# Two FFN blocks' rows: three quarters reloaded a block early, the last quarter written on chip

**Trace summary.** How to read it: one execution, slowest core, us unless ns; L and a number is a source line. 1 busy time by engine, 2 the same in 40 slices (tenths; PEclk the granted TensorE clock), 3 DMA queues, 4 the chain that set the end, 5 groups by cost and what they waited for, 6 DMA issues and landing times.

```text
span 1075.7 us, 13315 instructions
## 1 busy us (share of the span) xinstructions
PE 973.8 (91%) x4480; PEld 472.2 (44%) x4480; DVE 590.9 (55%) x1376; ACT 410.5 (38%) x618; POOL 170.4 (16%) x151
## 2 busy tenths in 40 slices
PE   5869669967888989999898899999999999999998
PEld 5534336423333434444444444444444444444443
DVE  5599995875689873334877876322222332222212
ACT  2365764458654632225543531222222321222200
POOL 3111202003456540111201200110000001000000
PEclk9989887988998989999999999999999999999999
DMA  8658353270100011234235214222000112000011
GB/s 291 219 165 215 79 175 89 60 223 2 38 20 30 20 73 55 79 108 118 40 117 156 39 40 157 79 69 88 0 0 0 51 45 102 0 0 0 0 40 40
DMA packets 33737, 83.90 MB, mean 78 GB/s; under 512 B 2976, under 2 KB 2976, under 8 KB 30368
## 3 DMA queue, kind: packets, MB, share of 16 engines
q1 hardware_dynamic: 32544, 75.00, 21.4%
q0 software_dynamic: 1152, 8.39, 4.2%
HBM read 64.50 MB, written 18.87 MB: 78 GB/s over the span
## 4 chain that ended last, share of the span: by engine, by line
PE 69%; DVE 15%; ACT 6%; issue 6%; DMA 2%; SPq 1%; POOL 1%; ACTq 0%; DVEq 0%
PE ps L1089 32%; PE ps L1102 21%; PE ps L1056 7%; PE ps L1078 4%; PE ps L1044 2%; DVE R L802 2%; ACT R L531 2%; PE ps L1115 2%; ACT w_all L522 1%; DVE hid L780 1%; DMA w_all<-wmod_dram 1%; DVE hd L811 1%; PE ps L1068 1%; DMA hid<-idx_dram 1%; DVE xa L791 1%
## 5 line engine op out<-in xcount | busy, mean ns | idle before, releaser
L1089 PE MATMUL ps<-h,w_all 128*128 128x512 f16 x2112 | 468.3, 384 | 18.2 <-DVE hd L811 15.7
L1089 PEld LDWEIGHTS ps<-h,w_all 128*128 (+1 forms) x2112 | 208.0, 99 | 275.4 <-issue 21.1
L1102 PE MATMUL ps<-w_all,hid 128*128 128x512 f16 x1056 | 231.3, 381 | 2.3 <-DVE w_all L979 2.3
L811 DVE SCALAR_TENSOR_TENSOR hd<-ps,col,sg 128x512 f32<-128x512 f32 x88 | 65.9, 749 | 177.9 <-ACT sg L502 177.9
L1102 PEld LDWEIGHTS ps<-w_all,hid 128*128 128x128 f16 x1056 | 103.6, 98 | 127.2 <-DVE w_all L979 2.8
L502 ACT ACTIVATE sg<-ps,col 128x512 f32<-128x512 f32 x88 | 60.1, 683 | 209.0 <-PE ps L1089 208.6
L825 DVE SCALAR_TENSOR_TENSOR hd<-ps,col,gbB 128x512 f32<-128x512 f32 x32 | 24.0, 751 | 155.5 <-PE ps L1102 155.3
L407 POOL TENSOR_TENSOR h<-h,h 128x512 f16<-128x512 f32 x32 | 37.5, 1192 | 395.2 <-ACT h L487 395.2
L507 ACT ACTIVATE hid<-hd 128x512 f32 (+1 forms) x88 | 55.0, 628 | 105.6 <-DVE hd L811 105.6
L1078 PE MATMUL ps<-hid,w_all 128*128 128x512 f16 x352 | 88.6, 415 | 6.5 <-ACT w_all L522 6.5
L1056 PE MATMUL ps<-WQ,work 128*128 128x512 f16 x384 | 89.1, 395 | 4.0 <-DVE col L915 3.1
(11 more groups left out here) (102 smaller groups left out, 762.1 us busy)
## 6 DMA issues: line engine op xcount, KB each, us to landing
R<-x_dram SPq DMA_DIRECT2D x16, 1024.0 KB, 7.0
xa<-x_dram SPq DMA_DIRECT2D x15, 1024.0 KB, 6.4
hid<-idx_dram SPq DMA_DIRECT2D x44, 256.0 KB, 7.2
R<-bias_dram POOLq DMA_DIRECT2D x8, 1024.0 KB, 8.2
out_dram<-R SPq DMA_DIRECT2D x32, 256.0 KB, 2.2
x_dram<-R SPq DMA_DIRECT2D x7, 1024.0 KB, 5.1
w_all<-wmod_dram SPq DMA_DIRECT2D x6, 1024.0 KB, 15.2
h<-idx_dram SPq DMA_DIRECT2D x11, 256.0 KB, 2.6
```

The lines of the kernel that those rows point to most:

```text
L811: v.scalar_tensor_tensor(hd[:, s], bank(GU[2 * s + 1]), c_kappa, sg[:, s], ALU.mult, ALU.mult) \
L1089: ins = nc.tensor.matmul(bank(GU[2 * s + t]), W[wp][:, bass.ds(at, P)], h2[hp][:, s, k], start=(k == 0 and i == 0), stop=(k == K - 1 and i ...
L1102: ins = nc.tensor.matmul(bank(QY[par]), hid[hp][:, bass.ds(at, P)], W[wp][:, w_at:w_at + BLK], start=(j == 0 and i == 0), stop=(j == J - 1 ...
```

**Starting point.**

- time, median of three: 1074.4 us
- the profiled execution: time, span: 1077.47 us, 1075.7 us
- busy share of the span: PE, DVE, ACT, POOL: 91%, 55%, 38%, 16%
- TensorE clock granted, share of full speed: 0.955
- chain that ended last: PE, DVE, ACT, issue, DMA: 69%, 15%, 6%, 6%, 2%
- reload `xa<-x_dram`, `work<-x_dram` in the stretch 195 to 275 us, issue to landing: 7.9 us, 10.8 us

**Reference program.**

```python
mod = (silu(c) @ wmod).reshape(2, 6, 1, 512)
sa, ca, ga, sb, cb, gb = six parts; ga and gb kept at least 0.25 from zero
h = layernorm(x) * (1 + ca) + sa
q = relu(rope_rotate(h @ W_Q));  t = tanh(q + hh_b)
t = group_norm(t, 32 groups of 16) * gn_weight + gn_bias
x = x + ga * swapaxes(t, 1, 2).reshape(x.shape)
h = layernorm(x) * (1 + cb) + sb
w = lut[idx]                       # 16-entry table, for gate, up (1376 x 512) and down
x = x + gb * ((silu(h @ gate.T) * (h @ up.T)) @ down.T)
```

**Patch.**

- `xb` is a view of R[0]. The first three quarters of FFN block 0 go to `xa` and of block 1 to `xb`, issued after the bias store and ahead of the last attention block's stores. The last quarter is written straight to `xa` and `xb` by `residual`, and stored from there.
- The statistics of both blocks take chunk 15's and 16's masks into their reciprocal square root. ScalarE and TensorE take the two blocks earlier among the chunks, 15 and later behind them; the index loads of chunks 19 to 21 come after the stores.

```diff
--- before.py
+++ after.py
@@ -175,6 +175,8 @@
         bias_rows = [h2[b].rearrange("p s k n -> p (s k n)").bitcast(F32) for b in range(BATCH)]
 
 
+        xb = R[0].rearrange("p (a n) -> p a n", a=A)
+
         idx_sel = [h32[:, i].bitcast(I32) for i in range(2)]
         bit = [sq[:, i].bitcast(I32) for i in range(2)]
         mask = [xa[:, i].bitcast(I32) for i in range(3)]
@@ -195,7 +197,7 @@
         wq_in = sem("wq_in"); const_in = sem("const_in"); rope_in = sem("rope_in")
         mod_in = [sem(f"mod_in{s}") for s in range(6)]
         idx_in = [sem("idx_in0"), sem("idx_in1")]
-        x2_out = sem("x2_out"); x2_rest = sem("x2_rest"); y_out = [sem("y_out0"), sem("y_out1")]
+        x2_out = sem("x2_out"); x2_next = sem("x2_next"); x2_rest = sem("x2_rest"); y_out = [sem("y_out0"), sem("y_out1")]
         id_zero = sem("id_zero"); id_ready = sem("id_ready"); wq_all = sem("wq_all")
         dstep = sem("dstep")
         silu_c = sem("silu_c"); vec_mm = sem("vec_mm"); row_mm = sem("row_mm")
@@ -232,10 +234,17 @@
 
         @block.sync
         def _(sp):
-            def load_x(src, m, tile=xa):
-
-                reach(sp, xt_ready, K * m if tile is xa else 0)
-                sp.dma_start(tile[:], src).then_inc(x_in if tile is xa else x_in_h, 16)
+            def load_x(src, m):
+
+                reach(sp, xt_ready, K * m)
+                sp.dma_start(xa[:], src).then_inc(x_in, 16)
+
+            def load_early_rows():
+
+                sp.wait_ge(xt_ready, K * NB)
+                sp.wait_ge(x2_out, 16 * (NB - 1))
+                sp.dma_start(xa[:, 0:A - 1], x2_rows[0, 0][:, 0:A - 1]).then_inc(x_in, 16)
+                sp.dma_start(xb[:, 0:A - 1], x2_rows[0, 1][:, 0:A - 1]).then_inc(x_in_h, 16)
 
             def load_idx(w, par):
 
@@ -302,23 +311,24 @@
                     load_idx(w, w % 2)
                 if last:
                     store_bias(1)
+                    load_early_rows()
                 if not last:
                     sp.wait_ge(x2_ready, K * (q + 1))
                     sp.dma_start(x2_of_block(0, q), R[q % 2].rearrange("p (q n) -> p q n", q=A)).then_inc(x2_out, 16)
                 else:
                     for k in range(K):
                         sp.wait_ge(x2_ready, K * q + k + 1)
-                        sp.dma_start(x2_rows[0, k][:, q], R[q % 2][:, k * C:(k + 1) * C]) \
-                          .then_inc(x2_rest if k else x2_out, 16)
+                        src, done = ((xa[:, A - 1], x2_out), (xb[:, A - 1], x2_next))[k] if k < 2 else \
+                            (R[q % 2][:, k * C:(k + 1) * C], x2_rest)
+                        sp.dma_start(x2_rows[0, k][:, q], src).then_inc(done, 16)
+            for w in range(AHEAD * (NB + 1) - 1, SUMMED):
+                load_idx(w, w % 2)
             sp.wait_ge(x2_out, 16 * NB)
-            load_x(x2_rows[0, 0], LN_B[0])
-            load_idx(AHEAD * (NB + 1) - 1, 1)
-            sp.wait_ge(x2_rest, 16 * (K - 1))
-            load_x(x2_rows[0, 1], LN_B[1], H)
-            for w in range(AHEAD * (NB + 1), SUMMED):
-                load_idx(w, w % 2)
+            sp.wait_ge(x2_next, 16)
+            sp.wait_ge(x2_rest, 16 * (K - 2))
 
             sp.wait_ge(lo_ready, K * (LN_B[1] + 1))
+            sp.wait_ge(idx16_ready, SUMMED)
             for w in (SUMMED, SUMMED + 1):
                 load_idx(w, w % 2)
             with sp.Fori(SUMMED // 2 + 1, NCH // 2) as i:
@@ -437,6 +447,8 @@
             split_lo(LN_B[0], h2[0][:, 0], h2[1][:, 0])
             split_lo(LN_B[1], h2[0][:, 1], h2[1][:, 1])
 
+            pool.wait_ge(gt_ready, K * NB)
+            pool.wait_ge(x2_rest, 16 * (K - 2))
             some_pairs(SUMMED, SUMMED % 2)
             w = SUMMED
             for u in range(S * J):
@@ -572,10 +584,9 @@
                 else:
                     half_idx(w + 4, 0)
                 summed_out(w + 2, 0)
-                if last:
-                    half_idx(w + 5, 1)
-                summed_out(w + 3, 1)
-                half_idx(w + 6, 0)
+                if not last:
+                    summed_out(w + 3, 1)
+                    half_idx(w + 6, 0)
 
             with act.Fori(0, NB - 1) as q:
                 attn_block(q, False)
@@ -585,20 +596,25 @@
 
 
             w = AHEAD * NB
+            half_idx(w + 1, 1)
+            act.wait_ge(x2_out, 16 * NB)
+            norm(LN_B[0])
+            summed_out(w - 1, 1)
+            act.wait_ge(vec_ready, 2)
+            affine(LN_B[0], CB, SB, 0, h2[0][:, 0], lambda: None)
+            half_idx(w + 2, 0)
+            act.wait_ge(x2_next, 16)
+            norm(LN_B[1], xb)
             half_idx(w + 3, 1)
             summed_out(w, 0)
+            summed_out(w + 1, 1)
             half_idx(w + 4, 0)
-            summed_out(w + 1, 1)
+            affine(LN_B[1], CB, SB, 0, h2[0][:, 1], lambda: None)
             half_idx(w + 5, 1)
-            act.wait_ge(vec_ready, 2)
-            summed_out(w + 2, 0)
-            norm(LN_B[0])
-            affine(LN_B[0], CB, SB, 0, h2[0][:, 0], lambda: None)
-            norm(LN_B[1], H)
-            for h in range(2):
-                affine(LN_B[1], CB, SB, 0, h2[0][:, 1], lambda: None, halves=(h,))
-                summed_out(w + 3 + h, 1 - h)
-            summed_out(w + 5, 1)
+            for i in range(2, 6):
+                summed_out(w + i, i % 2)
+            act.wait_ge(gt_ready, K * NB)
+            act.wait_ge(x2_rest, 16 * (K - 2))
 
 
             silu(0, 0, 0)
@@ -689,7 +705,7 @@
                     steps.mark(ins)
                 steps.wait()
 
-            def stats(m, x_=xa):
+            def stats(m, x_=xa, masks_par=None):
 
                 if x_ is xa:
                     late = not isinstance(m, int) or m > LN_B[1]
@@ -705,7 +721,7 @@
                 step(ins)
                 reach(dve, xn_ready, m)
                 step(v.tensor_scalar(ls[:, 0], mv[:, :, 1], EPS, None, ALU.add))
-                rsqrt(ls[:, 0], ls[:, 1], ls[:, 2])
+                rsqrt(ls[:, 0], ls[:, 1], ls[:, 2], masks_par)
                 v.scalar_tensor_tensor(ls[:, 3], mv[:, :, 0], -1.0, ls[:, 2], ALU.mult, ALU.mult) \
                  .then_inc(ln_stats, 1)
 
@@ -757,13 +773,13 @@
                 v.tensor_tensor(Hg, Hg, gs[:, 3].unsqueeze(2).broadcast_to((P, A * GRP, GSZ)), ALU.mult) \
                  .then_inc(g_ready, 1)
 
-            def residual(n, r):
+            def residual(n, r, to=()):
 
                 dve.wait_ge(rows_added[r], 16 * (n // 2 + 1))
                 for k in range(K):
                     Rk = R[r][:, k * C:(k + 1) * C]
                     dve.wait_ge(gt_ready, K * n + k + 1)
-                    v.scalar_tensor_tensor(Rk, bank(TB[k % 2]), gnw[:, k:k + 1], Rk, ALU.mult, ALU.add) \
+                    v.scalar_tensor_tensor(to[k] if k < len(to) else Rk, bank(TB[k % 2]), gnw[:, k:k + 1], Rk, ALU.mult, ALU.add) \
                      .then_inc(x2_ready, 1)
 
             def masks(w, par):
@@ -945,23 +961,23 @@
                     masks(w + 4, 0)
                 if q == NB - 2:
                     scales_of_ffn()
-                residual(q, half)
                 if last:
-                    masks(w + 3, 1)
-                    masks(w + 4, 0)
+                    dve.wait_ge(xt_ready, K * NB)
+                    dve.wait_ge(x2_out, 16 * (NB - 1))
+                residual(q, half, (xa[:, A - 1], xb[:, A - 1]) if last else ())
 
             for q in range(NB):
                 attn_block(q, q % 2, q == NB - 1)
 
 
             w = AHEAD * NB
-            masks(w + 1, 1)
-            masks(w + 2, 0)
-            stats(LN_B[0])
-            masks(w + 3, 1)
-            stats(LN_B[1], H)
-            masks(w + 4, 0)
-            masks(w + 5, 1)
+            dve.wait_ge(x2_ready, K * NB)
+            masks_free(w - 1)
+            stats(LN_B[0], xa, 1)
+            masks_free(w)
+            stats(LN_B[1], xb, 0)
+            for i in range(1, 6):
+                masks(w + i, i % 2)
             for b in range(BATCH):
                 dve.wait_ge(row_mm, BATCH + b + 1)
                 step(gate_of(gbB[:, b], bank(QY[b]), hd[:, 0], hd[:, 1]))
@@ -1148,8 +1164,8 @@
                 sum_chunk(w + 2, 0)
                 if scales:
                     mod_vec((SB, CB))
-                sum_chunk(w + 3, 1)
                 if not last:
+                    sum_chunk(w + 3, 1)
                     transpose_g(q, q + 1)
 
             pe.wait_ge(row_ready, 1)
@@ -1159,13 +1175,13 @@
             pe.wait_ge(vec_ready, 2)
             attn_block(NB - 1, last=True)
             w = AHEAD * NB
-            for i in range(3):
+            sum_chunk(w - 1, 1)
+            transpose_x(LN_B[0], NB)
+            sum_chunk(w, 0)
+            sum_chunk(w + 1, 1)
+            transpose_x(LN_B[1], NB, xb)
+            for i in range(2, 6):
                 sum_chunk(w + i, i % 2)
-            transpose_x(LN_B[0], NB)
-            sum_chunk(w + 3, 1)
-            transpose_x(LN_B[1], NB, H)
-            sum_chunk(w + 4, 0)
```

(1 more changed line is left out.)

**Outcome.** The kernel now needs 0.64% more time.

The changed kernel takes 1081.58 us (median of 17 runs, 1076.9 to 1084.1), the kernel before 1073.26 us (17 runs, 1071.26 to 1078.56). The ratio over all runs is 1.0064, 95% interval 1.0050 to 1.0079: slower by 0.64%, or 6.9 us of 1073.3.

The account below looks back on a forecast made before the run. It took handoffs, with no engine full, to set the time between the first sample's last projection and the first FFN matmul. The end moved from about 271.1 to about 275, 4 us later; 1074.4 + 4 gave 1078 us, range 1071 to 1083.

Parts of the forecast that it names:

- The reload starts near 215.4, behind the bias store, and lands near 222; the masks end near 229.5.: Reload queued behind the bias store: start 5 us earlier, landing 222; statistics (2.47) and the rest with eight masks end near 229.5.
- ScalarE's next index pass and TensorE's next sum wait for the masks of chunk 15, woven into the statistics.: In block 0's statistics: index pass (1.15) and sum wait for masks ending near 229.5; before, done by about 225.
- About 1 us of waiting for the sum.: On ScalarE, after the first norm (2.94) and before an evacuation (2.40): about 1 us of waiting for TensorE's sum.
- The second affine starts near 255.: On ScalarE, the second block's affine starts near 255, after the passes added from 229.5.
- the sum over ScalarE's passes: From 229.5 to near 255: index passes 1.15 each, norms 2.94 and 2.83, waiting about 1, evacuations 2.40 each, first affine 6.8.
- From there to the first gate matmul about 20.3 us; the end at 275.: Behind the second affine's start: 2.8 until transposes are done, four sums of 3.9, evacuation 2.40; end 4 us later.
- The change takes the last quarter's trip through DRAM off the path.: Before the first FFN matmul: the last quarter's DRAM trip leaves the path; the early reload starts 5 us earlier.
- Everything after shifts along, so 1078.: Behind the first FFN matmul, everything moves by the same 4 us: 1074.4 + 4 gives 1078.
- within 0.5% of the kernel before: Whole kernel: time within 0.5% of before, chance 0.55; faster by over 0.5% 0.12, slower by over 0.5% 0.33.
- its base, 1074.4 from three runs: Whole kernel: the time before the change, 1074.4 us, to which the forecast added 4 us.

**Why the change made it slower, and what the prediction had right.**

The main cause: in the new order, VectorE's masks of table chunk 15 stand behind its wait for the reloaded rows, and ScalarE and TensorE need those masks to go on. In the changed kernel VectorE idles 9.27 us for the rows, TensorE 13.15 and ScalarE 10.74 us for the masks; the stretch from chunk 14's masks to the first gate matmul took 68.18 us, before 62.75. With those masks alone put back ahead of the wait, and so no longer woven into the statistics, it took 62.49 and the kernel 1077.13 us, ratio 1.0022 (0.9995 to 1.0049). So the stretch was won back whole. The kernel's median came down by 4.5 of 8.3 us; the interval of what is left reaches to no difference, and no run shows where it is lost. The run undoes the waiting and the weaving together: about 2.3 of its 5.7 us are the shorter statistics and an index pass that no longer stands ahead of the norm.

With the DMA part of the change alone and the old order, the stretch took 62.31 us and the kernel 1072.77 against 1073.26; with the new order alone, whole rows reloaded late, 70.56 and 1087.26 us. So the order loses, by the place of those masks, and the DMA part is neutral. That four sums now stand at the end is not the loss: they stood there too when the stretch was 62.49 us, and with one of them moved ahead of the second block's transposes it was 70.89, longer still. The Trainium skill's PSUM — Partial Sum Buffer, section "Engine vs sequencer instructions", says that the queues of ScalarE, VectorE and GpSimdE are strict FIFO; the trace agrees, since VectorE idled 9.27 us with eight masks behind the wait whose inputs were there: put ahead of it, they ran 6.3 us after chunk 14's began, and behind it 18.1 us.

Point by point. Times of the changed kernel are counted on the clock of the kernel before, 1.24 us later, as the stretch began at 207.21 us and before at 208.45:

- *The reload starts near 215.4, behind the bias store, and lands near 222; the masks end near 229.5.* The end held, at 229.8, but by misses that cancel. The reload was issued at 214.4, as the bias store's issue took 0.59 us and not 1.70; it took 8.8 us to land, where 6.6 were left for it, so the statistics start at 223.3; and from there to the last mask it took 6.5 us and not 7.5.
- *ScalarE's next index pass and TensorE's next sum wait for the masks of chunk 15, woven into the statistics.* Held, and it is the main cause. In the kernel before both were done at 221.5 and not at about 225; the sum does not use that figure.
- *About 1 us of waiting for the sum.* Too small: ScalarE stood 2.15 us for it, because that sum of 16 matmuls took 6.11 us, where the last sums were reckoned at 3.9.
- *The second affine starts near 255.* 255.6: the sum over ScalarE's passes held to 0.6 us, again by misses that cancel, as the first affine took 6.2 us where 6.8 were reckoned.
- *From there to the first gate matmul about 20.3 us; the end at 275.* 21.1 us, and 276.6: 5.4 us later and not 4. The terms written down (2.8, four times 3.9, 2.40) add up to 20.8 and not to 20.3; measured were 2.6, 16.00 at a mean granted clock of 0.87, and 2.40.
- *The change takes the last quarter's trip through DRAM off the path.* This step failed: the trip was not on the path, as the prediction's own rows had it. The norm of the kernel before came 15 us after the rows, behind ScalarE's passes and an index load, and the early reload alone moved the stretch by 0.44 us. The new order first put the reload on the path, and then the early rows gave back 2.4 us of it.
- *Everything after shifts along, so 1078.* This too fell short: the median is 1081.58, the ratio worth 6.9 us. Of this some 5 us are the shift; the rest lies behind the first gate matmul, where the profiled executions took from 801.4 to 807.0 us to the end. The shorter ones (the masks put ahead, the DMA part alone, one sum moved; 801.4 to 801.6) had TensorE's clock at 1.00 from 28 to 64 us behind that matmul; before and after (804.5 and 805.6) had 0.95 and 0.93, the new order alone (807.0) 0.91. Why the changed kernel has the longer ones more often was not isolated.

The time lies inside the range, near its top; that it would stay within 0.5% of the kernel before was held the likeliest, and it went 0.64%, by the 1.4 us more in the stretch and by what lies behind it. That 1078 is only 3.6 us off is in part luck: its base, 1074.4 from three runs, lies 1.1 us above the 1073.26 of 17, and a rise of 4 us was forecast where 6.9 were measured.

**What to carry to other kernels.**

Before a load is moved earlier, look whether it ends a wait on the chain at all: here the norm that needs the rows started 15 us after they had landed, and loading them early moved the first gate matmul by 0.4 us. When work is reordered to meet an early load, keep on each engine, ahead of the wait, what other engines need and what does not depend on the load; eight masks, 2.8 us of work, cost 5.7 us behind it and woven into what follows it. Weaving independent work into a chain of small dependent steps is only free if that work may be as late as the chain; nor was it free for the chain, as the first block's statistics took 6.9 us with the masks between their steps and 5.3 without.

**What the hardware showed.**

An early load is not fast because it is early. In the changed kernel the reload of 768 KB, issued 0.7 us after the 1 MB bias store, took 8.8 us to land, and 8.1 to 8.6 in the three other runs that issue it there; with whole rows reloaded later, behind the stores, 1024 KB took 6.0, and in the kernel before, where index loads follow it closely, 7.9. What the early one shares its time with was not isolated. The DMA view (KB each, median us from issue to landing) of after:

```profile
bias_dram<-h SPq DMA_DIRECT2D x1, 1024.0 KB, 6.7
xa<-x_dram SPq DMA_DIRECT2D x1, 768.0 KB, 8.8
```

The same view of the run that reloads whole rows behind the stores, in the new order:

```profile
bias_dram<-h SPq DMA_DIRECT2D x1, 1024.0 KB, 6.0
...
xa<-x_dram SPq DMA_DIRECT2D x1, 1024.0 KB, 6.0
```

So issuing it 5.85 us earlier (5.97 against 11.82, counted from the first mask of chunk 14) brought the statistics only 3.06 us forward.

And a stop of TensorE is paid twice. The windows view of after: the sum of chunk 14, the 13.1 us in which TensorE did nothing, the sum of chunk 15, the sums of 16 and 17:

```profile
core 0: us, PE busy (x) PEld busy (x) DVE busy (x) ACT busy (x) POOL busy (x), PEclk, DMA share, GB/s
...
211.80:215.50 3.70, 3.66 (x18) 1.50 (x16) 0.99 (x2) 0.01 (x1) 0.00 (x0) 1.00 0.78 238
215.50:228.60 13.10, 0.00 (x0) 0.00 (x0) 6.42 (x27) 2.36 (x4) 0.00 (x0) 0.67 0.73 254
228.60:234.74 6.14, 6.13 (x18) 2.41 (x19) 5.13 (x23) 3.97 (x5) 0.00 (x0) 0.59 0.34 87
239.20:246.26 7.06, 7.05 (x34) 3.02 (x31) 1.88 (x5) 5.85 (x9) 4.59 (x4) 1.00 0.04 6
```

The granted clock was 1.00, its upper level of 2.4 GHz, for the first sum. Over the stop it averaged 0.67 and over the sum behind it 0.59, between the two levels of 1.2 and 2.4 GHz, and it was 1.00 again for the next two: 6.13 us of busy time for one sum behind the stop, 3.66 for one ahead of it and 7.05 for two later. The Trainium skill's TensorE: Matmul & The Clock Gate, Part 1, gives 1.2 GHz as the clock of an idle array and 2.4 GHz as that of a busy one; the trace agrees in direction, with 0.67 over the 13.1 us without a matmul and 1.00 over the sums of 16 and 17.
